# Gated cross attention and a mixture of experts: high weight parts by a second transfer instead of by ScalarE copies

**Profile.** How to read it: one execution, slowest core, us unless ns; L and a number is a source line. 1 busy time by engine, 2 the same in 40 slices (tenths; PEclk the granted TensorE clock), 3 DMA queues, 4 the chain that set the end, 5 groups by cost and what they waited for, 6 DMA issues and landing times.

```text
span 316.7 us, 5555 instructions
## 1 busy us (share of the span) xinstructions
PE 282.7 (89%) x1346; PEld 212.2 (67%) x1353; DVE 214.6 (68%) x621; ACT 183.1 (58%) x405; POOL 135.4 (43%) x129
## 2 busy tenths in 40 slices
PE   6757599989995787999999999999999999999970
PEld 3322146668884256888888888888888888888740
DVE  0969986787897965766667667667667676676520
ACT  2695669994458233664655655646646556556430
POOL 8103944330000342365464665554654644633431
PEclk9997969985555599999999999999999999999996
DMA  5999994658943252355455655755555564665310
GB/s 177 355 364 348 348 352 166 236 165 277 377 150 128 27 150 69 62 89 119 84 98 119 106 101 97 126 106 98 92 120 91 97 124 76 104 129 64 42 23 0
DMA packets 31822, 46.36 MB, mean 146 GB/s; under 512 B 5868, under 2 KB 16880, under 8 KB 31792
## 3 DMA queue, kind: packets, MB, share of 16 engines
q0 software_dynamic: 9008, 19.32, 33.4%
q1 hardware_dynamic: 19760, 26.54, 25.2%
q10 hardware_dynamic: 3024, 0.15, 0.5%
HBM read 28.62 MB, written 19.21 MB: 151 GB/s over the span
## 4 chain that ended last, share of the span: by engine, by line
PE 81%; DVE 8%; issue 3%; DMA 3%; ACT 2%; POOLq 1%; SPq 1%; DVEq 0%; ACTq 0%
PE bank L893 34%; PE bank L919 17%; PE bank L874 5%; PE bank L779 5%; PE bank L702 4%; PE bank L766 4%; PE bank L739 3%; DMA region<-in_mask_SxS_bk_dram 3%; PE bank L903 3%; DVE stats L973 1%; PE bank L749 1%; PE bank L808 1%; DVE before_hi L1006 1%; PE bank L729 1%; PE bank L929 1%
## 5 line engine op out<-in xcount | busy, mean ns | idle before, releaser
L444 POOL DMA_INDIRECT out_dram<-y_sb,slot_row x39 | 63.3, 1622 | 84.1 <-ACT y_sb L666 53.0
L1270 DVE TENSOR_TENSOR wo_lo<-wo_sb,wo_hi 128x512 fp32r<-128x512 f32 x76 | 49.2, 689 | 44.8 <-ACT wo_hi L651 43.6
L651 ACT ACTIVATE wo_hi<-wo_sb 128x512 fp32r x76 | 43.8, 624 | 42.8 <-PE bank L919 38.4
L436 POOL DMA_INDIRECT xg<-normed_rows,slot_row x39 | 40.8, 1045 | 55.2 <-DMA normed_rows<-extra 39.5
L893 PE MATMUL bank<-wi_hi,xgT_hi 128*128 x156 | 45.6, 413 | 0.9 <-ACT xgT_hi L634 0.9
L893 PE MATMUL bank<-wi_lo,xgT_hi 128*128 x156 | 42.8, 396 | 0.0
L893 PE MATMUL bank<-wi_hi,xgT_lo 128*128 x156 | 42.4, 393 | 0.0
L641 ACT ACTIVATE gate<-bank 128x256 f32<-128x256 f32 x39 | 15.0, 386 | 39.7 <-PE bank L893 39.7
L893 PEld LDWEIGHTS bank<-wi_lo,xgT_hi 128*128 128x128 f32 x156 | 29.4, 189 | 6.9
L893 PEld LDWEIGHTS bank<-wi_hi,xgT_lo 128*128 128x128 f32 x156 | 29.3, 188 | 6.7
L893 PEld LDWEIGHTS bank<-wi_hi,xgT_hi 128*128 128x128 f32 x156 | 26.5, 189 | 4.7 <-issue 1.1
(11 more groups left out here) (160 smaller groups left out, 472.5 us busy)
## 6 DMA issues: line engine op xcount, KB each, us to landing
wi_sb<-in_L_ffn_wi_dram SPq DMA_DIRECT2D x16, 512.0 KB, 9.6
normed_rows<-wo_sb SPq DMA_DIRECT2D x4, 1024.0 KB, 5.0
out_dram<-wo_sb SPq DMA_DIRECT2D x4, 1024.0 KB, 7.8
wo_sb<-in_L_ffn_wo_dram SPq DMA_DIRECT2D x8, 512.0 KB, 7.0
wo_sb<-in_x_dram SPq DMA_DIRECT2D x3, 1024.0 KB, 10.6
before_hi<-in_ctx_dram SPq DMA_DIRECT2D x4, 256.0 KB, 9.5
wo_sb<-in_x_dram SPq DMA_DIRECT2D x2, 512.0 KB, 6.5
xg<-normed_rows,slot_row POOLq DMA_INDIRECT x39
```

Source lines behind the costliest of these rows:

```text
L436: pool.indirect_dma_start(xg[:, q, :], None, rows, bass.IndirectOffsetOnAxis(ap=slot_row[:, j:j + 1], axis=0)).then_inc(s_g[q], 16)
L444: pool.indirect_dma_start(out, bass.IndirectOffsetOnAxis(ap=slot_row[:, j:j + 1], axis=0), y_sb[:, j % 2, :], None, bounds_check=tokens - ...
L651: act.activation(wo_hi[:, c, :], wo_sb[:, bass.ds(e, 1), c, :].rearrange("p a d -> p (a d)"), ACT.Copy).then_inc(s_woh, 1)
L1270: dve.tensor_tensor(wo_lo[:, c, :], wo_sb[:, bass.ds(e, 1), c, :].rearrange("p a d -> p (a d)"), wo_hi[:, c, :], ALU.subtract).then_inc(s_ ...
```

**Starting point.**

| what | value |
|---|---|
| median of 3 runs | 314.43 us (314.35 to 320.87) |
| the profiled execution | 318.43 us, span 316.7 us |
| TensorE matmul busy | 282.7 us, 89% |
| VectorE busy | 214.6 us, 68% |
| ScalarE busy | 183.1 us, 58% |
| GpSimd busy | 135.4 us, 43% |
| DMA | 46.36 MB, 146 GB/s over the span |

**Computes.**

```
x = x + tanh(g_xattn) * softmax(mask((ctx Wq + bq)(ctx Wk + bk)^T / sqrt(H) * layernorm(x)))
xf = layernorm(x)                                   # 2048 tokens x 512
top_logits, top_idx = top_k(xf @ w_gate, 2)         # 8 experts
h0, h1 = ragged_dot(sorted_x, wi_0), ragged_dot(sorted_x, wi_1)
out = ragged_dot(silu(h0) * h1, wo)                 # M = 256
x = x + tanh(g_ffn) * sum over the 2 experts of softmax(top_logits) * out
```

**Patch.** GpSimd's four copies for expert 0 and ScalarE's 28 copies for experts 1 to 7 go. GpSimd's queue reads all of wi_0 and wi_1 a second time from DRAM, straight into the float32r tile `wi_hi`, in 16 transfers of 512 KB. The subtraction for a low part waits for both transfers. Besides, the offsets of exp move from ScalarE to VectorE; `attend(b, 1)` goes ahead of the coefficients; transposes use three banks from tile NT - 7 on; the fillers of TensorE (`warm`) are moved and half of the last 24 are dropped; the Newton steps of the second norm go between the one-hots of the second group, and the tile counts begin earlier.

```diff
         ps_logit = [bank[5 if i // KT in (1, 3) and i < NT - 1 else 7][:, i * E:(i + 1) * E] for i in range(NT)]
-        ps_xT = [bank[6]] * (NT - KT) + [bank[6], bank[0], bank[1], bank[6]]
+        ps_xT = [bank[{NT - 7: 0, NT - 5: 1, NT - 3: 0, NT - 2: 1}.get(i, 6)] for i in range(NT)]
...
         def low_quarter(eng, e, c):
 
             if c == 0:
-                eng.wait_ge(s_hi[e], 1)
+                eng.wait_ge(s_wi[e], 32)
+                eng.wait_ge(s_hi[e], 32)
             if c == DC - 1 and e >= 1:
                 eng.wait_ge(s_split, e)
             ins = eng.tensor_tensor(wi_lo[:, e, c, :], wi_sb[:, e, c, :], wi_hi[:, e, c, :], ALU.subtract)
...
-
-            pool.wait_ge(s_wi[0], 32)
-            for c in range(DC):
-                last = pool.tensor_copy(wi_hi[:, 0, c, :], wi_sb[:, 0, c, :])
-            last.then_inc(s_hi[0], 1)
+            def load_hi(e):
+
+                for w, wi in enumerate((wi_0, wi_1)):
+                    pool.dma_start(wi_hi[:, e, :, w * M:(w + 1) * M], wi[e].rearrange("(c p) m -> p c m", p=P))\
+                        .then_inc(s_hi[e], 16)
+
+
+            pool.wait_ge(s_x[B], 16)
+            for e in (0, 2, 3):
+                load_hi(e)
+            pool.wait_ge(s_st, 1)
+            load_hi(SCRAP_AT[1])
             pool.wait_ge(s_esc, 2)
             split_low(pool, 0)
+            pool.wait_ge(s_cT, B)
+            load_hi(C_AT)
...
 
+            pool.wait_ge(s_x1, KT * (B - 1))
+            load_hi(PROB_AT[0])
+            pool.wait_ge(s_x1, NT)
+            load_hi(PROB_AT[1])
+            pool.wait_ge(s_sq, NT)
+            load_hi(SCRAP_AT[0])
             pool.wait_ge(s_slot, 1)
             pool.wait_ge(s_zst, 16)
...
             def exp(b, k):
                 i = KT * b + k
-                act.wait_ge(s_t2, i + 1)
-                act.wait_ge(s_esc, 1 if i < KT else 2)
-                link(act.activation(ebi[:, i:i + 1], smax[:, i:i + 1], ACT.Copy, scale=nesc[:, i:i + 1]))
+                act.wait_ge(s_eb, i + 1)
                 act.activation(prob[b % SOFT_BUFS][:, k, :], prob[b % SOFT_BUFS][:, k, :], ACT.Exp, scale=esc[:, i:i + 1],
                                bias=ebi[:, i:i + 1], accum_out=esum[:, i:i + 1]).then_inc(s_e, 1)
...
                         turned(i - LAG)
                         variance(i - LAG)
-                    if b >= 1 and k < 2:
-                        split_hi(b + 1, k)
-                if b == 0:
-                    split_hi(SCRAP_AT[1], 0)
-                    split_hi(SCRAP_AT[1], 1)
 
...
             for k in range(KT):
                 turned(at + k)
                 variance(at + k)
                 exp(B - 1, k)
-                if k < 2:
-                    split_hi(C_AT, k)
...
             turned(NT - 1)
             variance(NT - 2)
             variance(NT - 1)
-            split_hi(SCRAP_AT[0], 0)
-            split_hi(SCRAP_AT[0], 1)
             act.activation(table_trial[:, :], tgates[:, 0:1], ACT.Silu)
-            for e in PROB_AT:
-                split_hi(e, 0)
-                split_hi(e, 1)
             act.wait_ge(s_gap, 1)
             link(act.activation(tgap[:, :], gap[:, :], ACT.Tanh, scale=0.5))
...
@@ -754,14 +740,14 @@
                 await_x1(pe, b, k)
                 if i == 0:
                     pe.wait_ge(s_wTc, 1)
-                elif i == NT - 3:
+                elif i < NT - 7:
+                    pe.wait_ge(s_xTc, i)
+                elif i == NT - 7:
                     pe.wait_ge(s_t1, NT - 1)
-                elif i == NT - 2:
+                elif i == NT - 5:
                     pe.wait_ge(s_t1, NT)
-                elif i == NT - 1:
-                    pe.wait_ge(s_xTc, NT - 3)
                 else:
-                    pe.wait_ge(s_xTc, i)
+                    pe.wait_ge(s_xTc, {NT - 6: NT - 7, NT - 4: NT - 5, NT - 3: NT - 6, NT - 2: NT - 4, NT - 1: NT - 3}[i])
...
                               start=True, stop=True)
+                    pe.wait_ge(s_t2, NT)
+                if g < 2:
+                    warm(bank[3], 5)
                 pe.wait_ge(s_ch, g + 1)
...
                 turn(i)
-                if i == NT - 6:
-                    pe.wait_ge(s_t2, NT - 1)
-                if i >= NT - 6:
-                    warm(bank[2], 2)
                 route(i - 1)
                 if i == NT - 5:
                     count(0)
                 if i == NT - 2:
                     count(1)
             route(NT - 1)
-            warm(bank[2], 2)
             place(0)
             place(1)
+            warm(bank[3], 4)
             count(2)
...
             pe.wait_ge(s_wo, 16 * E)
             pe.wait_ge(s_slot, 1)
-            warm(ps_y[0], 24)
+            warm(ps_y[0], 12)
             pe.wait_ge(s_eid, 1)
             this = expert(0)
...
                 dve.wait_ge(s_t1, i + 1)
                 dve.tensor_tensor_reduce(s, s, ps_mask[i % 2][:, :], 1.0, -3e38, ALU.add, ALU.max,
                                          smax[:, i:i + 1]).then_inc(s_t2, 1)
+                dve.wait_ge(s_t2, i + 1)
+                dve.tensor_tensor(ebi[:, i:i + 1], smax[:, i:i + 1], nesc[:, i:i + 1], ALU.mult).then_inc(s_eb, 1)
...
             for b in range(1, B):
                 attend(b, 0)
+                attend(b, 1)
                 coefficients(KT * (b - 1), KT * b, b)
-                attend(b, 1)
                 residual(b - 1, 0)
                 attend(b, 2)
                 residual(b - 1, 1)
...
-            for i in range(*GROUPS[1]):
-                onehots(1, i)
+
+            dve.wait_ge(s_sq, NT)
+            at = step(guessed(1, 0, NT))
+            for n, i in enumerate(range(*GROUPS[1])):
+                if n >= 3:
+                    onehots(1, i)
+                    continue
+                onehot_lane(1, i, 0)
+                need(at)
+                at = step(squared(1, 0, NT))
+                onehot_column(1, i, 0)
+                need(at)
+                at = step(error(1, 0, NT))
+                onehot_lane(1, i, 1)
+                need(at)
+                at = step(better(1, 0, NT, rstd[:, :] if n == 2 else None))
+                onehot_column(1, i, 1).then_inc(s_oh, 1)
+            norm_at = at
             top2(NT - KT, NT - 1)
             top2(NT - 1, NT)
...
-            step(dve.tensor_tensor(gap[:, :], top[:, :, 0], top[:, :, 1], ALU.subtract))
+            gap_at = step(dve.tensor_tensor(gap[:, :], top[:, :, 0], top[:, :, 1], ALU.subtract))
             step(dve.tensor_copy(extra[:, :, TOP_K:2 * TOP_K], index[:, :, 0:TOP_K]))
-            dve.wait_ge(s_sq, NT)
-            link(guessed(1, 0, NT))
-            link(squared(1, 0, NT))
-            link(error(1, 0, NT))
-            at = step(better(1, 0, NT))
+            need(norm_at)
+            dve.tensor_tensor(extra[:, :, 2 * TOP_K + 1], mean2[:, 0, :], rstd[:, :], ALU.mult)
+            dve.tensor_copy(extra[:, :, 2 * TOP_K], rstd[:, :]).then_inc(s_norm, 1)
+            need(gap_at)
+            dve.tensor_tensor(gap[:, :], gap[:, :], rstd[:, :], ALU.mult).then_inc(s_gap, 1)
 
...
```

More of the change, by code:

```diff
@@ L233, in gated_attention_moe @@
         s_esc = sem("score_scales_ready")
+        s_eb = sem("exp_offsets_ready")
         s_e = sem("exp_done")
@@ L521, in variance @@
                                accum_out=mv[:, 1, i, 1:2]).then_inc(s_sq, 1)
[L523 to L538, removed]
             def turned(i):
@@ L1075, in locate, with onehot_lane, onehot_column @@
                 link(column(a, z))
+            def onehot_lane(g, i, c):
+                return dve.tensor_scalar(onehot(g, 0, i, c), lane_row[:, :], lane_of[:, i, c:c + 1], None, ALU.is_equal)
+            def onehot_column(g, i, c):
+                return dve.tensor_scalar(onehot(g, 1, i, c), lane_row[:, :], column_of[:, i, c:c + 1],
+                                         token1[:, i:i + 1], ALU.is_equal, ALU.mult)
             def onehots(g, i):
                 for c in range(TOP_K):
-                    dve.tensor_scalar(onehot(g, 0, i, c), lane_row[:, :], lane_of[:, i, c:c + 1], None, ALU.is_equal)
-                    last = dve.tensor_scalar(onehot(g, 1, i, c), lane_row[:, :], column_of[:, i, c:c + 1],
-                                             token1[:, i:i + 1], ALU.is_equal, ALU.mult)
+                    onehot_lane(g, i, c)
+                    last = onehot_column(g, i, c)
                 last.then_inc(s_oh, 1)
@@ L1098, in _ @@
             score_scales(0, KT)
+            dve.wait_ge(s_esc, 1)
             for k in range(KT):
@@ L1105, in _ @@
             score_scales(KT, NT)
+            dve.wait_ge(s_esc, 2)
             dve.wait_ge(s_tg, 1)
@@ L1165, in _ @@
             pick_at = step(picked(a, z))
-            need(at)
-            at = step(squared(1, 0, NT))
+            cmp_at = step(dve.tensor_tensor(cmp_c[:, :, :], bcast(ps_rank[:, NT, :].unsqueeze(2), [P, E, NT]),
+                                            bcast(step_row[:, :].unsqueeze(1), [P, E, NT]), ALU.is_gt))
```

(15 more changed lines are left out.)

**Outcome.** Change in run time: +2.8%.

The changed kernel takes 324.36 us (median of 10 runs, 322.78 to 325.84) and the kernel before, beside it, 317.08 us: the ratio is 1.0278, with an interval of 1.0235 to 1.0322. It is slower. The profiled execution spans 321.5 us against 316.7 us. The kernel before scatters far more (314.32 to 323.6 us), and its profiled run lies above its median, so the two traces are 4.8 us apart and the medians 7.3 us.

A forecast was written before the change was run, and what follows sets the result against it. Ahead of the tile loop it took ScalarE to bound 60 to 70 us, then TensorE with VectorE next. From 314.4 us, less 8 us of gains plus 2 us for transfers, gave 308.4 us; predicted 308.5 us, range 302 to 317 us.

The forecast's parts named there:

- a gain of 8 us: Ahead of the tile loop: ScalarE relief, TensorE's gain behind it and earlier extras with fewer fillers, about 8 us in sum.
- I give back 2 us: Ahead of the tile loop: 8 MB of added transfers mostly fit into queue gaps, but other transfers slide; 2 us lost.
- About 3.5 us: From 60 to 70 us, where ScalarE is full: some four copies and four offsets leave it, about 3.5 us saved.
- I take 3 us: From 70 to 95 us: TensorE idles less and may hold full clock longer, limited by VectorE's 4.1 us slack; 3 us.
- 1.5 us: Before the first gather: earlier Newton steps and norm operands let extras be stored sooner, with fewer fillers; 1.5 us saved.
- The strongest way to the other side: Second transfers delay x1 stores and wo loads, say 12 us, ending about 318 us; slower by over 2% had chance 0.15.

**Why the prediction was wrong.**

The forecast was 308.5 us, from a gain of 8 us on ScalarE's and TensorE's path less 2 us for the transfers. The changed kernel took 324.36 us. The main cause is the 8 MB of second transfers: with all else of the change kept and only the copies put back, the kernel took 315.01 us, so the transfers cost 9.4 us there, net of what ScalarE gains by losing the copies.

**"I give back 2 us" for the transfers.** This is the term that failed most. It priced them as bytes, much of which fit into gaps of the DMA queues, with some loads and stores that slide. Two traces without any other difference, the changed kernel's and that with the copies put back, show where their cost falls (spans 321.5 and 313.2 us):

| milestone, us | copies put back | changed | added |
|---|---|---|---|
| slots ready | 104.89 | 108.08 | 3.2 |
| first gather starts, after the slots | 0.29 | 3.07 | 2.8 |
| first gather to the gate of the second tile | 16.16 | 17.14 | 1.0 |
| that gate to the last tile's | 180.47 | 180.48 | 0.0 |
| last tile's gate to the end | 11.39 | 12.73 | 1.3 |

The gate is ScalarE's first instruction on the products of a tile; the first gather opens the tile loop.

The first line is mostly VectorE: the last residual ends 2.9 us later. The high parts land late behind full queues (that of expert 1 at 53.6 us, issued by 29.1 us). GpSimd makes a low part in four quarters; these had been spaced by waits on VectorE, and now nine of them run back to back from 53.6 us and hold up VectorE's work. From the sixth residual to the ninth the changed kernel takes 13.8 us, with the copies back 9.7 us. GpSimd's own queue adds to the lateness: it stood from 40.3 to 47.7 us for the event that lets it issue expert 4's transfers, ahead of these quarters, and so could have begun them no earlier than 49.3 us. From 20 to 100 us the residuals add 0.8 us and the offsets 1.8 us (15.6 against 14.8 us, 5.7 against 3.9 us busy). Moving the quarters of experts 1 to 3 behind the last residual, with all transfers kept, brought that residual back to 75.93 us. The Trainium skill's page "SBUF — State Buffer", section "Who interferes with whom", says that VectorE and GpSimd share a pair of SBUF ports as an exclusive lock, and that a VectorE instruction with two SBUF inputs contends with a GpSimd instruction that reads SBUF. The trace agrees: residuals (up to 1.85 us, median 0.75 us) and offsets (up to 1.07 us, median 0.16 us) have both inputs in SBUF and were stretched, and so was a comparison (15.15 instead of 0.29 us) beside the quarters moved behind the last residual, while the operation that reads scores from PSUM kept 742 ns.

The second line is the extras, values kept beside each row, 64 KB in all, whose landing releases the first gather: in the kernel before the trace names them as its releaser, and there as here it starts 0.9 us after they land. Issued at 102.31 us into queues that still moved 369 GB/s, they took 7.9 us to land; with the copies back, and also with only the last three high parts copied, 3.0 us. With those three copied the kernel took 321.01 us, 3.4 us less. The third line is TensorE starting the tiles at half speed: it idled 2 us between the fillers and the first transposes, its granted clock was 0.55 from 117 to 119 us (mostly the lower of its two levels, 1.2 GHz), and its first four products took 2.06 us instead of 1.20 us. With 24 fillers instead of 12 they took 1.19 us. The last line, 1.3 us after the last tile, appears in every profiled kernel with the transfers; its cause stays open.

**"About 3.5 us" from ScalarE's full window and "I take 3 us" behind it.** The first is some four copies and four offsets off ScalarE from 60 to 70 us, the second what TensorE gains after that. ScalarE did fall from 9.81 to 6.78 us between 60 and 70 us, but VectorE rose from 7.92 to 9.65 us in the same window. That was GpSimd's doing more than the offsets': with GpSimd's quarters moved out of the stage VectorE was busy for 7.45 us there, the offsets included, and with the offsets back on ScalarE still for 9.78 us. The prediction counted VectorE's slack only from 70 us on, and took a 286 ns instruction off ScalarE without putting its cost on VectorE. TensorE's granted clock from 70 to 95 us was 0.61 to 0.64 instead of 0.50, but its busy time fell as well, from 24.6 to 20.5 us: it waited for VectorE, 4.3 us in all.

**"1.5 us" from earlier extras and fewer fillers.** The extras were indeed issued 1.7 us earlier. What releases the gather is their landing, and that came later. In the trace with the copies back the term is there: the gather starts 0.29 us after the slots, against 1.56 us in the kernel before. In the kernel's time nothing of it is left: the rest of the change, without the transfers, is level with the kernel before (ratio 0.9986, interval 0.9936 to 1.0037). That run keeps the copies, so it does not show what their removal alone would gain; no run does. With the transfers in their place and nothing else of the change, the kernel before lost 1%.

**The strongest way to the other side** named the right event, the transfers delaying what the first gather waits for, at 318 us. It named the x1 stores and the wo loads. The stores had landed by 99.6 us, since the last wo loads, issued by then, wait for them; the wo loads held up only TensorE's fillers, which began 0.27 us after the slots instead of 0.14 us. The gather waited for the extras, and the block between GpSimd and VectorE was not thought of. The kernel before shows it once: one residual took 1544 ns, the median 747 ns, beside GpSimd's first quarters (timeline of VectorE).

```profile
37.89 1.54 DVE L1028 SCALAR_TENSOR_TENSOR wo_sb<-before_hi,coef,wo_sb 128x512 f32<-128x512 f32 x1
```

The transfers cost 1%, some 3 us, when they alone were put into the kernel before (319.29 us) and 9.4 us beside the rest of the change. The traces offer three reasons: the offsets on VectorE get blocked too, the earlier extras meet fuller queues, and 12 fillers no longer reach to the late first tile. Putting the offsets back gave 322.35 us and the 24 fillers 322.84 us, each from 4 runs that overlap those of the changed kernel; how the 6 us divide among the three is not settled.

**What to carry to other kernels.**

A transfer that replaces a copy is not free because the engine it relieves was full. Ask when its last byte lands, which small transfer queues behind it, and which waits had kept two engines apart that the late data now lets run at the same time. Price moved work on the engine that receives it, in the same window in which it is taken off the other. And where the engine that issues the transfers also computes, the wait ahead of an issue holds up the work behind it, as GpSimd's wait until 47.7 us did here.

**What the runs showed of the hardware.**

- A VectorE instruction with both inputs in SBUF can wait for a whole run of GpSimd instructions, not for one: 15.15 us beside twelve quarters that took 14.68 us together. It need not: beside the four quarters of expert 0 in the same trace, without a pause from 35.90 us and 4.93 us together, VectorE's instructions got in after one quarter at most (a residual took 1.72 us), and beside the nine of the changed kernel a residual took at most 1.85 us. What makes the difference is not shown.
- 64 KB took 3.0 us to land on quiet queues (22 GB/s meanwhile, with the copies back), 4.3 us on emptying ones (136 GB/s, with only the transfers) and 7.9 us when issued into full ones (369 GB/s, the changed kernel).
- TensorE's granted clock over the first stage differs between executions: from 13 to 24 us it was 1.00 in the traces of the kernel before, the changed kernel and that with the copies back, and 0.53 to 0.56 in those with only the transfers, with the last three copied and with 24 fillers. The low stretch begins ahead of the first second transfer (23 us). The milestones above are therefore compared only among traces at 1.00.
